# A decoder's layer norms applied on ScalarE, with a scale and a bias per token, instead of on VectorE

## The edit

VectorE no longer computes (x - mean) * rstd for each tile. It computes shift = (mean * -1) * rstd for the four tiles of the half in one 128x4 instruction, and ScalarE computes rstd * x + shift with one activation (Identity, a scale and a bias per partition) for each tile. The step's place in the list stays as it was; readers of y wait for the same semaphore, which ScalarE now raises.

```diff
--- before.py
+++ after.py
@@ -402,6 +402,7 @@
         mhalf = sb("mhalf", [P, HT])
         wf3 = km[:, 6:8, :].rearrange("p a b -> p (a b)")[:, 0:3 * F3]
         rstd = sb("rstd", [P, TILES])
+        shift = sb("shift", [P, TILES])
         mx = sb("mx", [P, 4, 8])
         sm = sb("sm", [P, 4, 8])
         rc = sb("rc", [P, 4, 8])
@@ -449,7 +450,8 @@
         zeroed = sem("zeroed")
         unit_full = sem("unit_full")
         unit_read = [sem("unit_read0"), sem("unit_read1")]
-        ln_stat, ln_mv, ln_ve, ln_rstd, ln_y = (sem(n) for n in ("ln_stat", "ln_mv", "ln_ve", "ln_rstd", "ln_y"))
+        ln_stat, ln_mv, ln_ve, ln_rstd, ln_shift, ln_y = (
+            sem(n) for n in ("ln_stat", "ln_mv", "ln_ve", "ln_rstd", "ln_shift", "ln_y"))
         keys_spread = sem("keys_spread")
         sc_full = sem("sc_full")
         row_max, shifted, row_sum, row_rcp = (sem(n) for n in ("row_max", "shifted", "row_sum", "row_rcp"))
@@ -987,11 +989,10 @@
                     v.tensor_scalar(ve[:, sl], mv[:, sl, 1], EPS.get(L, 1e-5), None, ALU.add).then_inc(ln_ve, 1)
                 elif kind == "apply":
                     L, c = args
+                    sl = slice(HT * c, HT * (c + 1))
                     dve.wait_ge(ln_rstd, nth("stats", L, c) + 1)
-                    src = y if L in FROM_Y else x
-                    for t in range(HT * c, HT * (c + 1)):
-                        v.tensor_scalar(y[:, t, :], src[:, t, :], mv[:, t, 0:1], rstd[:, t:t + 1],
-                                        ALU.subtract, ALU.mult).then_inc(ln_y, 1)
+                    v.scalar_tensor_tensor(shift[:, sl], mv[:, sl, 0], -1.0, rstd[:, sl], ALU.mult, ALU.mult)\
+                        .then_inc(ln_shift, 1)
                 elif kind == "k" and args[0] == X3:
                     a, c = args
                     full(dve, ("k", a, c))
@@ -1288,7 +1289,14 @@
                 done(a_.activation(dst, bank(key)[:, :] if src is None else src, ACT.Copy, **kw), key)
 
             for kind, *args in SCHEDULE:
-                if kind == "lnT":
+                if kind == "apply":
+                    L, c = args
+                    act.wait_ge(ln_shift, nth("stats", L, c) + 1)
+                    src = y if L in FROM_Y else x
+                    for t in range(HT * c, HT * (c + 1)):
+                        a_.activation(y[:, t, :], src[:, t, :], ACT.Identity, scale=rstd[:, t:t + 1],
+                                      bias=shift[:, t:t + 1]).then_inc(ln_y, 1)
+                elif kind == "lnT":
                     L, c = args
                     key = ("lnT", L, c)
                     if L in FROM_Y:
```

## What the kernel has to compute

```python
def _layernorm(x, axis=-1, eps=1e-05):
    m = jnp.mean(x, axis=axis, keepdims=True)
    v = jnp.var(x, axis=axis, keepdims=True)
    return (x - m) / jnp.sqrt(v + eps)
...
    x = x + _L0_attn_ref(_layernorm(x, axis=-1), ...)
    x = x + _L0_xattn_ref(ctx_1024, _layernorm(x, axis=-1), ctx_1024, ...)
    x = x + _L0_ffn_ref(_layernorm(x, axis=-1), ...)
...
    x = x + _L3_xattn_ref(_layernorm(x, axis=-1), ctx_1024, ctx_1024, mask_BxS2_bf1, ...)
    x = x + _L3_ffn_ref(_layernorm(x, axis=-1), ...)
    return x
```

## The kernel as it stood

| what | value |
|---|---|
| time, median of 3 runs | 777.81 us (772.69 to 778.62) |
| profiled execution: its span | 776.9 us |
| TensorE matmuls, busy | 629.1 us, 81% of the span |
| VectorE, busy | 524.3 us, 67%, 1291 instructions |
| ScalarE, busy | 353.3 us, 45%, 734 instructions |
| GpSimd, busy | 244.8 us, 32% |
| short VectorE instructions: L927, 128x8 / L987, 128x4 | 0.19 us / 0.17 us |
| ScalarE copy of 64x64 out of PSUM, L1362 | 216 ns |

### One profiled run, no edit

How to read it: one execution, slowest core, us unless ns; L and a number is a source line. 1 busy time by engine, 2 the same in 40 slices (tenths; PEclk the granted TensorE clock), 3 DMA queues, 4 the chain that set the end, 5 groups by cost and what they waited for, 6 DMA issues and landing times. The chain is left out here.

```text
span 776.9 us, 11592 instructions
## 1 busy us (share of the span) xinstructions
PE 629.1 (81%) x4252; PEld 480.4 (62%) x4260; DVE 524.3 (67%) x1291; ACT 353.3 (45%) x734; POOL 244.8 (32%) x178
## 2 busy tenths in 40 slices
PE   3777999765999978766999989797987869878644
PEld 1345666544787755554888867676875648646422
DVE  6577776758768587655783474858559696486565
ACT  3545664422434537543343335253264434554436
POOL 5112343410233222341222235353136355232200
PEclk9989999866999999977999999999999899999865
DMA  9001000000122120010122314250022400000000
GB/s 344 15 8 75 0 1 1 1 1 1 51 72 81 42 109 1 0 41 0 43 82 82 116 46 110 82 141 9 1 62 51 100 9 3 1 1 1 0 0 28
DMA packets 17294, 35.24 MB, mean 45 GB/s; under 512 B 1747, under 2 KB 12118, under 8 KB 16982
## 3 DMA queue, kind: packets, MB, share of 16 engines
q1 hardware_dynamic: 17238, 34.50, 15.1%
HBM read 25.58 MB, written 0.52 MB: 34 GB/s over the span
## 5 line engine op out<-in xcount | busy, mean ns | idle before, releaser
L574 PE MATMUL score<-parts 128*128 128x512 f32 x576 | 159.8, 415 | 10.7 <-DVE pr L1185 6.2
L1496 POOL TENSOR_TENSOR pr<-pr,rc 128x512 f32<-128x512 f32 x80 | 83.5, 1044 | 195.8 <-DVE rc L927 195.8
L1418 ACT ACTIVATE pT<-score 128x512 f32<-128x512 f32 x96 | 57.0, 597 | 147.3 <-PE score L574 145.6
L574 PEld LDWEIGHTS score<-parts 128*128 128x128 f32 x576 | 104.6, 195 | 30.8 <-DVE pr L1185 6.0
L1185 DVE TENSOR_TENSOR pr<-score,pT 128x512 f32<-128x512 f32 x96 | 65.8, 689 | 84.6 <-ACT pT L1418 84.4
L1512 POOL TENSOR_TENSOR parts<-moe,parts 128x512 fp32r<-128x512 f32 (+1 forms) x32 | 59.8, 1870 | 173.2 <-ACT parts L1406 173.2
L574 PEld LDWEIGHTS ptb<-pT,vb 128*128 128x128 f32 (+1 forms) x768 | 78.5, 183 | 47.0 <-ACT pT L1341 35.4
L574 PEld LDWEIGHTS ptb<-moe,pr 128*128 128x128 f32 x768 | 100.6, 195 | 7.8 <-issue 2.4
L574 PE MATMUL ptb<-pT,vb 128*128 128x128 f32 (+1 forms) x768 | 87.8, 274 | 19.8 <-ACT pT L1341 19.6
L574 PE MATMUL ptb<-moe,pr 128*128 128x128 f32 x768 | 102.5, 279 | 0.0
L1346 ACT ACTIVATE pr<-pr 128x512 f32<-128x512 f32 x80 | 50.3, 629 | 103.5 <-DVE pr L932 103.4
(11 more groups left out here) (203 smaller groups left out, 939.1 us busy)
## 6 DMA issues: line engine op xcount, KB each, us to landing
moe<-in_w SPq DMA_DIRECT2D x16, 768.0 KB, 4.4
vb<-km SPq DMA_DIRECT2D x64, 128.0 KB, 2.4
moe<-in_w SPq DMA_DIRECT2D x16, 384.0 KB, 3.4
moe<-in_w3qkv SPq DMA_DIRECT2D x1, 1536.0 KB, 6.4
sB<-in_packB SPq DMA_DIRECT2D x1, 1024.5 KB, 9.0
sA<-in_packA SPq DMA_DIRECT2D x1, 899.5 KB, 5.0
km<-in_wf SPq DMA_DIRECT2D x1, 768.0 KB, 4.4
x<-in_x SPq DMA_DIRECT2D x2, 256.0 KB, 4.2
```

What stands on the lines that cost most here:

```text
L574: return nc.tensor.matmul(o, l, r, start=first, stop=last, **kw)
L1418: a_.activation(sg[:, k % 2, :], score[2 * (k % 2)][:, :], ACT.Silu).then_inc(silued, 1)
L1496: p_.tensor_tensor(p3, p3, spread(rc[:, g % 4, :], [[1, 8], [0, S]]), ALU.mult).then_inc(normed, 1)
```

## Measured

The kernel now needs 1.8% more time.

The changed kernel takes 790.10 us (median of 4 runs, 789.95 to 790.65), beside 778.21 us (772.69 to 779.76) for the kernel before on the same chip: ratio 1.0184, 95% interval 1.0135 to 1.0233. It is slower by 1.8%. The profiled execution has a span of 788.2 us against 776.9, so 11.3 us more.

The account below looks back on a forecast made before the run. TensorE (81% busy) was taken to bound most of the kernel, so only its waits count. The terms 5 + 2 + 0.5 - 1 - 4 gave +2.5 us on 777.8: 780.0 us expected, range 770.0 to 791.0.

Parts of the forecast that it names:

- the 300 ns of the estimate: One 128x128 application on ScalarE was estimated at 0.30 us, four at 1.2 us, as much as VectorE's 1.1 us.
- The largest term: TensorE's 22 stalls on applied rows: one more instruction and hand-over each, about 0.25 us, 5 us slower in all.
- The term for attention: Inside attention, ScalarE's applications delay the copy of the turned weights, 0.2 to 0.3 us at some eight places: 2 us slower.
- VectorE's room: Attention steps where VectorE is full (sums, statistics) get up to 1.2 us of room each, worth perhaps 4 us faster.
- The opening: Removing the 6.95 us VectorE application beside a GpSimd memset lets the key spread start about 1 us earlier.
- The end: In the last norm ScalarE waits for a shift that comes only at 748.45, before its next gates: 0.5 us slower.

## Review

### Why the prediction was wrong

The forecast was no change, 780 us; the kernel took 790.1 us, 1.8% more, inside the range given but outside the band of 1% in which most of the chance stood.

**The main cause: ScalarE needs 478 ns for one application, not the 300 ns of the estimate.** Four take 1.65 us, where VectorE took 1.12 and the prediction put 1.2. When the activation was made a copy with a constant scale, which leaves the norm out of the computation and takes away the two operands per partition (scale and bias) with nothing else moved, one application took 293 ns, four took 0.91 us, and the kernel ran in 775.25 us, a ratio of 1.0005 to the kernel before. So the 185 ns of the two operands are enough to make the loss. The error was readable in the trace before: out of PSUM, a copy of 128x512 took 597 ns, an activation with a bias per partition 687 ns and one with a scale and a bias 777 ns, 90 ns for each operand. These are the rows of the kernel before (count, nanoseconds min/median/max, first and last start).

```profile
L1288 ACT ACTIVATE y<-unit x6: 597/597/599, 15.4 to 297.0; 128x512 f32<-128x512 f32 x6
...
L1387 ACT ACTIVATE y<-unit,sB x4: 687/687/688, 171.3 to 361.1; 128x512 f32<-128x512 f32 x4
...
L1297 ACT ACTIVATE yT<-unit,sB x4: 774/777/778, 254.7 to 390.1; 128x512 f32<-128x512 f32 x4
```

The estimate lay between a 64x64 copy (216 ns) and a 128x512 activation with one operand (0.71 us), and it has no term for the second operand. The price is not the whole miss. On a straight line between the two kernels (four in 0.91 us, ratio 1.0005, and in 1.65 us, 1.0184) the foreseen 1.2 us would have cost about 0.7%, 5 to 6 us and not 2.5; that is an estimate, and it leaves about 3 us to the sizes of the other terms.

The Trainium skill, page "ScalarE: Activation LUTs", section "What ACT_TABLE_LOAD costs", states the operand's price: an activation with an immediate scale and bias takes 186 ns plus 0.833 ns per element, each operand of one value per partition adds about 93 ns, and activations back to back overlap by about 93 ns. An estimate from these figures gives 293 ns for 128 elements with constants and 479 ns with both operands; the traces show 293 and 478. Four overlapping would take about 1.64 us by the same estimate; the trace shows 1.65.

**The largest term was mis-sized.** The prediction said that each stall before the transposes of an applied norm grows by 0.25 us, one instruction and one hand-over, 5 us in all. The instruction and hand-over were right, 0.19 us; but the four longer activations add 0.53 us, and a plain exposed stall grew by about 0.72 us (in the first expert stage from 0.18 to 0.90). It also counted 22 stalls, where weight loads and matmuls are listed for the same stall; the matmuls' row has 10. In all, TensorE's idle time before these transposes grew by 12.1 us (34.7 to 46.8). Five of the ten stalls grew by 0.70 to 0.73 us. Where the applications of two norms stand close together in the list a stall grew by 1.07 us, and where a second norm reads the result of the first by 1.96. Between the second attention stack and its experts the later application held back a weight copy of ScalarE, GpSimd's 2.3 us subtraction then ran ahead of the next norm's power, and the stall grew from 5.58 to 8.75 us. One stall shrank, from 2.40 to 1.09 us: there VectorE's four applications had taken 3.17 us beside a 2.36 us instruction of GpSimd, and ScalarE's take 1.65 beside the same. With nine applications left on ScalarE and the nineteen others, which nine of these ten stalls wait for, put back on VectorE, the idle time was 35.0 us, and the kernel took 0.9% more than before.

**The term for attention had the right mechanism and too small a size.** The prediction said that the activations, in some eight attention steps, would delay the copy of the turned weights that TensorE needs next, and took 2 us. TensorE's idle time for that copy grew by 9.5 us (19.8 to 29.3). At one place, 2.9 us of it, ScalarE also stood 1.59 us in front of the copy, waiting for a shift; the prediction has no such term, and with the activations of 0.91 us TensorE's wait there was still 2.89 us. With the nine applications that stand before the copy back on VectorE the idle time was 20.0, and with the copy made before the activations, all of them still on ScalarE, 19.8. That order brought the ratio only from 1.0184 to 1.0146, some 3 us, with intervals that overlap: the norm's transposes had about 1.6 us of slack at the place looked at, not a step, and began to wait in turn. Part of the 9.5 us is no loss, as the next paragraph says: with the nine alone on ScalarE TensorE's whole idle time grew by 4.2 us, with the nineteen others alone by 10.3.

**VectorE's room was booked at 4 us and cannot be confirmed.** VectorE fell from 67% to 62% busy. Filling its room again with 1.1 us of unused work at 26 of the 28 places moved TensorE's waits by about 2 us, and the time by 0.5% with intervals that overlap. TensorE's shorter wait for GpSimd's product, 7.1 us, looks like the gain, but nearly half of it is the same loop waiting elsewhere: it shrank back to 3.8 us when only the copy of the weights was moved ahead. Whether these 3.8 us are VectorE's room stays open.

**The opening gained nothing, where 1 us was foreseen.** The application that stood 6.95 us beside a GpSimd memset is gone, and VectorE's key spread (copies of the keys, one for each head) began at 16.67 us in place of 17.24, but ScalarE's own part of the spread had to wait for its four activations until 17.99 us, where it began at 16.1 before; TensorE was 0.3 us ahead at the first scores and 0.3 us behind from the third.

**The end** cost about twice the 0.5 us foreseen. The mechanism was right: ScalarE starts the last norm only when its shift comes, at 759.00 us, and the stall behind it grew from 4.98 to 6.13 us.

### What to carry to other kernels

When work moves from a busy engine to an idle one, its duration there stands in every chain that waits for it, so price it with a row of the same engine that has the same operands, since here two operands per partition made 293 ns into 478. An engine that is half idle over the span can still be the one waited for: look at what stands right behind the new work in its order, here the copy that TensorE needs next, and at whether the new work's own input is there by then. And when several waits of one loop change together, add up the idle time of the whole loop before calling one of them a gain.

### What the runs showed of the hardware

The fixed price of an operand per partition on ScalarE was not expected: 597, 687 and 777 ns for a 128x512 activation out of PSUM with none, one and two of them, and 293 against 478 ns for 128x128 in SBUF.

VectorE instructions took longer beside GpSimd's in both kernels, but not with the same partners. The old application, a 128x128 tensor_scalar, stood up to 6.95 us beside GpSimd's memset; the new 128x4 shift, issued beside the same memset, took 0.17 us.

```profile
9.76 6.96 POOL L1488 MEMSET vb<- 128x4096 f32 x2
9.85 0.17 DVE L994 SCALAR_TENSOR_TENSOR shift<-mv,rstd 128x4 f32<-128x4 f32 x1 [1.12 <-POOL rstd L1485]
```

Beside GpSimd's tensor_tensor, though, the shift took 0.61 us (133.44 to 134.05, and GpSimd's instruction ended at 134.02), and ten of the 28 shifts, all beside a tensor_tensor of GpSimd, took 0.6 to 1.26 us in place of 0.16. So the 28 took 10.1 us in all, where the prediction had 5. The Trainium skill, page "SBUF — State Buffer", section "Who interferes with whom", states that VectorE and GpSimd lock a shared pair of ports for a whole instruction, and that a VectorE instruction with two SBUF inputs is held only against a GpSimd instruction that reads SBUF. By that rule the shift, with two inputs, passes the memset and waits for the tensor_tensor; the trace agrees in both.
